# The five engines' programs of a GNN layer emitted into the main part of the program, without a Block

**Profiler page.** One profiled execution on the slowest core, in us unless ns is written; L12 is line 12 of the kernel. 1 busy time (PEld: TensorE's weight loads), 2 busy tenths in 40 slices (PEclk: granted clock), 3 DMA queues, 4 the chain that ended last, 5 costly groups with the idle time before them and its releaser, 6 DMA issues.

```text
span 224.4 us, 2548 instructions; the slowest of 8 cores (221.9 to 224.4 us)
## 1 busy us (share of the span) xinstructions
PE 153.0 (68%) x688; PEld 71.6 (32%) x688; DVE 157.3 (70%) x337; ACT 81.1 (36%) x149; POOL 37.5 (17%) x23
## 2 busy tenths in 40 slices
PE   0018999999989999899899689999949700000000
PEld 0002444444433444344344244444428600000000
DVE  0368866984885875688579488974877867896654
ACT  0175452752632545055053233532050000027762
POOL 1003530303053033030312303223000000000000
PEclk9999999999999999999999999999999985555555
DMA  5999999999999999999999999999999999799995
GB/s 199 294 326 329 331 331 356 330 325 337 340 357 343 325 344 353 329 333 340 345 323 338 312 345 349 340 335 351 331 363 330 349 336 314 227 312 312 325 348 162
DMA packets 12895, 72.77 MB, mean 324 GB/s; under 512 B 1361, under 2 KB 2514, under 8 KB 7762
## 3 DMA queue, kind: packets, MB, share of 16 engines
q1 hardware_dynamic: 12736, 72.36, 96.4%
q10 hardware_dynamic: 146, 0.26, 0.4%
HBM read 71.57 MB, written 1.05 MB: 324 GB/s over the span
## 4 chain that ended last, share of the span: by engine, by line
DMA 85%; DVE 6%; issue 6%; SPq 1%; DVEq 0%
DMA adj_ring<-rows 50%; DMA adj_ring<-cols 29%; DMA h_parts<-cols 6%; DVE mask L416 2%; DVE flags L430 2%; DVE stats L383 1%; DVE flags L525 0%; SPq L246 0%; DVE flags L535 0%; DVE rstd L406 0%; DVE newt L404 0%; DVE newt L401 0%; DVE x_own L458 0%; SPq L258 0%; DVEq L378 0%
## 5 line engine op out<-in xcount | busy, mean ns | idle before, releaser
L566 PE MATMUL ps_z<-mask,h_parts 128*128 128x512 fp8e5 x512 | 117.7, 384 | 1.9 <-POOL h_parts L288 1.6
L566 PEld LDWEIGHTS ps_z<-mask,h_parts 128*128 128x128 f16 x512 | 50.3, 99 | 65.1 <-issue 6.8
L416 DVE TENSOR_SCALAR mask<-adj_ring 128x2048 uint8<-128x2048 f32 x32 | 47.1, 1473 | 25.7 <-DMA adj_ring<-rows 25.7
L430 DVE TENSOR_SCALAR_CACHE_REDUCE flags<-adj_ring 128x1792 uint8<-128x1792 f32 x24 | 48.5, 2019 | 12.8 <-DMA adj_ring<-cols 11.8
L288 POOL TENSOR_TENSOR h_parts<-h_full,h_parts 128x1024 f16<-128x1024 f32 x16 | 36.8, 2298 | 117.2 <-ACT h_parts L318 117.2
L555 PE MATMUL ps_count<-mask,ones 128*128 128x512 fp8e5 x128 | 33.7, 386 | 20.1 <-DVE mask L416 20.1
L307 ACT ACTIVATE h_full<-x_ring,shift,rstd 128x256 f32<-128x256 f32 x56 | 29.1, 589 | 39.7 <-DVE shift L409 39.7
L356 ACT ACTIVATE own_flags<-mask 128x896 bf16<-128x896 fp8e5 (+1 forms) x15 | 14.1, 938 | 37.7 <-DVE mask L470 35.2
L555 PEld LDWEIGHTS ps_count<-mask,ones 128*128 128x128 f16 x128 | 12.3, 99 | 36.2 <-issue 22.5
L383 DVE BATCH_NORM_STATS2 stats<-x_ring 128x6 f32<-128x256 f32 x56 | 19.6, 413 | 0.0
L318 ACT ACTIVATE h_parts<-h_full 128x1024 f16<-128x1024 f32 x16 | 16.9, 1057 | 1.9
(11 more groups left out here) (32 smaller groups left out, 48.7 us busy)
## 6 DMA issues: line engine op xcount, KB each, us to landing
adj_ring<-rows SPq DMA_DIRECT2D x32, 1024.0 KB, 23.7
adj_ring<-cols SPq DMA_DIRECT2D x24, 896.0 KB, 17.5
x_ring<-x SPq DMA_DIRECT2D x7, 1024.0 KB, 25.6
adj_ring<-cols SPq DMA_DIRECT2D x8, 448.0 KB, 6.8
h_parts<-cols SPq DMA_DIRECT2D x6, 448.0 KB, 7.3
x_own<-x SPq DMA_DIRECT2D x1, 1024.0 KB, 6.7
out<-x_own SPq DMA_DIRECT2D x1, 768.0 KB, 5.5
h_parts<-cols SPq DMA_DIRECT2D x1, 384.0 KB, 6.8
```

What stands on the lines that cost most here:

```text
L416: nc.vector.tensor_scalar(mask[:, g:g + ROW_GROUPS, :].rearrange("p g r -> p (g r)"), adj_ring[:, n % SLOTS, 0:ROW_GROUPS * R], 0.0, float ...
L430: nc.vector.tensor_scalar(flags[:, i % 2, 0:length], adj_ring[:, n % SLOTS, 0:length], 0.0, None, ALU.not_equal, ALU.add, accum_out=deg_pa ...
L566: last = nc.tensor.matmul(ps_z[fh][ih][:, :], h_part[:, h_slot(g), fh * P:(fh + 1) * P], moving(g, ih), start=(g == 0 and h_part is h_hi), ...
```

**Starting point.**

| what | us or share |
|---|---|
| median of 3 runs | 225.45 (225.11 to 226.13) |
| the profiled execution, its own time | 225.99 |
| its span, first to last instruction, slowest core | 224.4 (cores: 221.9 to 224.4) |
| TensorE busy | 153.0 (68%) |
| VectorE busy | 157.3 (70%) |
| ScalarE busy | 81.1 (36%) |
| GpSimd busy | 37.5 (17%) |
| data read from HBM | 71.57 MB, 324 GB/s with what is written |
| chain that ended last: DMA | 85% |

**Reference program.**

```python
# x: (8192, 256) f32; adj: (8192, 8192) f32, about 0.2% nonzero, diagonal 1; W: (256, 256); b: (256,)
def _layernorm(x, axis=-1, eps=1e-05):
    m = jnp.mean(x, axis=axis, keepdims=True)
    v = jnp.var(x, axis=axis, keepdims=True)
    return (x - m) / jnp.sqrt(v + eps)

def _L0_gnn_ref(input_features, adj, W, b):
    A = (adj != 0).astype(input_features.dtype)
    hidden = input_features @ W + b
    deg = jnp.sum(A, axis=0)
    return A @ hidden / deg[:, None]

h = jnp.maximum(_layernorm(x, axis=-1), 0.0)
x = x + _L0_gnn_ref(h, adj, W, b)
```

**Change tried.** The Block and its five decorators go. The five functions get names, and after the last of them is defined they are called in the order SyncE, GpSimd, ScalarE, VectorE, TensorE, with the engine as argument, so that their instructions are appended to the part of the program in which the constructor's own instructions stand. The bodies of the functions, their waits and the semaphores are unchanged.

```diff
-        block = ctx.enter_context(nc.Block())
-
-        @block.sync
-        def _(sp):
+        def sync_program(sp):
...
-        @block.gpsimd
-        def _(pool):
+        def gpsimd_program(pool):
...
-        @block.scalar
-        def _(act):
+        def scalar_program(act):
...
-        @block.vector
-        def _(dve):
+        def vector_program(dve):
...
-        @block.tensor
-        def _(pe):
+        def tensor_program(pe):
...
+
+        sync_program(nc.sync)
+        gpsimd_program(nc.gpsimd)
+        scalar_program(nc.scalar)
+        vector_program(nc.vector)
+        tensor_program(nc.tensor)
```

**After the run.** Run time stayed within half a per cent, down by 0.37%.

| | before | after |
|---|---|---|
| median, us (22 runs each) | 225.66 (224.71 to 226.86) | 224.86 (223.98 to 225.58) |
| ratio | | 0.9963, 95% interval 0.9949 to 0.9976 |
| profiled execution: its time, its span, us | 225.99, 224.4 | 224.66, 223.6 |
| time minus the span of the slowest core, us, median and extremes | 1.54 (1.49 to 1.60; 23 runs taken beside the first experiments) | 1.07 (1.00 to 1.10; 22 runs) |

The kernel is 0.37% faster: 225.66 x 0.0037 is 0.83 us, with 0.54 to 1.15 us by the interval. The last row of the table is worked out run by run. It is the part of a run's time that lies outside the span that the profile shows, and it fell by about 0.47 us; the prediction had no term for it.

What follows compares the result with a forecast made beforehand. The prediction took the kernel as bound by its loads and subtracted 0.25 us for the end's drain and barrier and 0.05 us for the start's branch from 225.45 us, giving 225.15 us; it predicted 225.2 us, range 224.4 to 226.0.

Steps and rivals of the forecast that it cites:

- No difference beyond half a per cent: Whole kernel: predicted 225.2 us, range 224.4 to 226.0, with a chance of 0.85 for within 0.5%.
- The reason given: Whole kernel: loads bind it, data queue packets filling 96.4% of the DMA engines' span; no wait, load or buffer changes.
- the sum: Both edges of the kernel: 225.45 - 0.25 - 0.05 = 225.15 us, 0.13% less.
- The end barrier and drain at 0.2 to 0.3 us: End of the kernel: drain and barrier add about 0.2 to 0.3 us behind the last store's landing.
- The earlier drains of the other four engines: Before the end, on all engines but SyncE: these drains run beside the loads and cost nothing.
- The branch at the start: Between the constructor's barrier and SyncE's first load: branch and everything else there cost at most 0.07 us.
- The way to a slower kernel: SyncE's or VectorE's tail: late instruction fetch holds it 1.4 us, about 226.6 us; chance 0.06 for slower by over 0.5%.

Runs made afterwards that it cites:

- the first experiments: Kernel after with the all-engine barrier put back alone, 225.67 us, ratio 1.0002; kernel after with the branch at the start put back alone, 224.91 us, ratio 0.9957.

**Why the prediction was right, and where its sum fell short.**

**The main cause.** The barrier of all five engines at the end of the Block was the cost. With that barrier put back alone, behind the straight programs, the kernel took 225.67 us beside 225.73 us before the change (ratio 1.0002, 0.9975 to 1.0028), and all of the time beyond the span was back (1.56 us). It cost in two places. Inside the span, the drain and the barrier's steps came behind the last store: 0.2 to 0.3 us from the wait for the store (223.8 us) to the release (224.1 us). Outside the span, the barrier kept GpSimd from ending until the store had landed. The time of a run beyond the span of its slowest core was 1.54 us before and 1.07 us after, and with a single wait for the last store added to GpSimd, without any barrier, it was 1.58 us over 12 runs. So holding all five engines costs no more there than holding GpSimd. The two parts, 0.2 to 0.3 and about 0.47 us, make 0.7 to 0.8 us, and the measured gain is 0.83 us (0.54 to 1.15).

**No difference beyond half a per cent, 225.2 us, 224.4 to 226.0: right.** The kernel took 224.86 us, 0.37% less. The reason given, that the loads bind the kernel and no wait or load of the programs changes, held: the data queue moved the same 12,736 packets, and its share of the span is 96.9% after 96.4%. The gain itself was 0.83 us where the sum had 0.30 us, and the time fell into the range with some luck: the missed part is only 0.2% of the time, and the sum began from 225.45 us, the median of three runs, where 22 runs gave 225.66 us.

**The end barrier and drain at 0.2 to 0.3 us: right for the span, and short for the time.** In the trace before, the last drain starts at 224.2 us and the engines are released at 224.4 us, and the trace with the barrier alone shows 0.2 to 0.3 us again. The step that failed is the sum: it took 225.45 us and subtracted only what lay inside the span. The page showed a profiled execution of 225.99 us with a span of 224.4 us, and the sum left these 1.59 us as they were, as if they were a constant. They are not: they change with the engine that ends last. They were 1.07 us where SyncE alone ended late, 1.20 us where SyncE, ScalarE and VectorE ended behind a barrier of their own, 1.32 us where TensorE waited with SyncE (one run), and 1.58 us where GpSimd did. So the term for the end of the Block was about 0.7 us instead of 0.25 us.

**"The earlier drains of the other four engines run beside the loads and cost nothing": right as said, but the barrier made these engines late.** In the run with the barrier alone the drains were indeed over at 155 us (GpSimd), 181 us (TensorE), 220 us (ScalarE) and 222 us (VectorE, beside the last store rather than the loads), all before the store's landing at 223.8 us. What costs is that GpSimd, 69 us after its drain, and TensorE, 43 us after its own, were still held in the program. That their endings run beside the loads where no barrier holds them is argued from the time beyond the span; no trace records these endings.

**The branch at the start, at most 0.07 us and 0.05 us in the sum: wrong in size, and of no weight.** With the branches put back alone the kernel took 224.91 us, ratio 0.9957 (0.9933 to 0.998), and the first load was issued at 1.07 us; without them it was issued at 1.06 us. The gap between the constructor's barrier and the first load, 0.07 us, stands there without the branch as well.
**The way to a slower kernel, an instruction fetch that holds the tail of SyncE or VectorE for 1.4 us and makes it 226.6 us: did not happen.** The two instruction queues carry 5 and 8 packets before and after, the first load is issued at 1.06 us in both, SyncE's wait for the last store is 1.4 us in both, and the gaps without a recorded cause in VectorE's last steps after the change are 0.05 us at most. The Trainium skill, Runtime: NRT & Kernel Launch, section Instruction fetch mechanics, says that a taken branch to code outside the fetched window stalls its engine for a fetch; with the branches, the first instructions of SyncE, ScalarE and GpSimd behind the constructor's barrier start within 0.01 us of their times without them, so none of these three shows such a stall. Whether the branches here leave the fetched window isn't shown.

**What stays open.** What GpSimd does in its longer ending isn't recorded in any trace here. The same page of the Trainium skill, section The ~15µs preamble/postamble breakdown, states that the runtime adds sequences of its own behind the kernel, a barrier over the engines and a reset of semaphores among them. The trace shows none of their instructions, so whether the longer ending lies there can't be said from these runs. The 1.32 us with TensorE waiting rest on one run. Of the 0.13 us by which a barrier of SyncE, ScalarE and VectorE raised the time beyond the span, it is open which of them, or the barrier itself, makes them.

**What to carry to other kernels.**

A barrier of all engines at the end of a program, behind one engine's wait for the last store, was paid twice here: in its own steps, and in the endings of engines that could have ended long before. If one engine's last wait already covers the outputs, try letting the others run off the end; GpSimd, and by one run TensorE, are the ones not to hold here. Before a saving at the edge of a program is summed up, take a run's time minus its span as a term of its own and ask which engine's last instruction sets it.

**What was not expected of the hardware.**

The time beyond the span depends on which engine ends late: 1.07 us for SyncE, 1.32 us for TensorE (one run), 1.58 us for GpSimd. It is also steady: within 0.1 us over the 22 runs of the kernel after, while the times themselves spread by 1.6 us. A difference of a few tenths of a microsecond that lies beyond the span, which the total of a few runs can't show, stands clear of that spread even in one run.
